# The bias of the second dense part's last product, added by VectorE while it empties the bank instead of by TensorE into it

**Profiler page.** The page is one execution under the profiler, slowest core; times in us unless marked ns, Lnnn a source line. Parts: engine busy times, 40 slices in busy tenths (PEclk is TensorE's granted clock), DMA queues, the critical chain, the costliest instruction groups (busy, mean ns, idle before and its releaser), DMA issues. The chain is left out here.

```text
span 2522.2 us, 42408 instructions
## 1 busy us (share of the span) xinstructions
PE 1899.1 (75%) x12041; PEld 1558.9 (62%) x12041; DVE 1873.4 (74%) x5168; ACT 1550.9 (61%) x3752; POOL 1569.4 (62%) x1292
## 2 busy tenths in 40 slices
PE   3488888887688888895999789996799999000675
PEld 2376776775566667684877578774488888000553
DVE  5599999999878878793899877769977776202543
ACT  0488888886667777684888777874466665000221
POOL 0888888858888888844888477731211110675587
PEclk9799999998799999997999999998899999555555
DMA  1244555544265455454677556652255544311353
GB/s 27 79 150 149 153 157 152 158 139 81 55 151 140 138 146 141 129 157 129 204 235 232 171 179 195 198 170 89 86 168 158 155 157 124 81 42 30 100 156 99
DMA packets 232922, 344.36 MB, mean 137 GB/s; under 512 B 68279, under 2 KB 86224, under 8 KB 232691
## 3 DMA queue, kind: packets, MB, share of 16 engines
q1 hardware_dynamic: 178291, 303.36, 39.2%
q0 software_dynamic: 54400, 38.30, 7.5%
HBM read 168.31 MB, written 173.55 MB: 136 GB/s over the span
## 5 line engine op out<-in xcount | busy, mean ns | idle before, releaser
L723 POOL TENSOR_TENSOR db_rs<-db_ve,half 128x4 f32<-128x4 f32 x98 | 131.2, 1339 | 424.1 <-DVE db_ve L790 423.0
L78 ACT ACTIVATE da_h<-da_x,da_nm,da_rs 128x128 f32<-128x128 f32 x784 | 322.1, 487 | 103.8 <-DVE da_nm L72 103.7
L484 POOL TENSOR_TENSOR da_rs<-da_ve,half 128x4 f32<-128x4 f32 x294 | 313.0, 1076 | 56.4 <-DVE da_ve L617 53.5
L565 PE MATMUL da_p<-ident,da_h 128*128 128x128 f32 x1176 | 175.5, 288 | 137.8 <-DVE da_x L652 109.6
L565 PEld LDWEIGHTS da_p<-ident,da_h 128*128 128x128 f32 x1176 | 139.3, 148 | 166.5 <-DVE da_h L66 115.9
L414 DVE BATCH_NORM_STATS2 da_st<-da_x 128x6 f32<-128x256 f32 x588 | 223.4, 421 | 8.7 <-DMA da_x<-in_x_dram 6.4
L770 PE MATMUL db_pa<-db_ht,w 128*128 128x512 f32 x392 | 203.2, 644 | 20.5 <-ACT db_ht L738 20.5
L99 PE MATMUL db_pa<-w,db_c1t 128*128 128x130 f32 x1568 | 209.7, 281 | 0.0
L99 PEld LDWEIGHTS db_pa<-w,db_c1t 128*128 128x128 f32 x1568 | 198.6, 197 | 9.2 <-issue 6.4
L518 ACT ACTIVATE da_ht<-da_p 128x512 f32<-128x512 f32 x294 | 169.2, 595 | 43.4 <-PE da_p L565 41.7
L78 ACT ACTIVATE db_h<-db_x,db_nm,db_rs 128x128 f32<-128x128 f32 x392 | 160.7, 484 | 36.1 <-DVE db_nm L72 36.0
(11 more groups left out here) (337 smaller groups left out, 5792.5 us busy)
## 6 DMA issues: line engine op xcount, KB each, us to landing
t<-db_g SPq DMA_DIRECT2D x97, 260.0 KB
da_x<-in_x_dram SPq DMA_DIRECT2D x98, 256.0 KB, 3.3
db_x<-t SPq DMA_DIRECT2D x98, 256.0 KB
t<-da_h SPq DMA_DIRECT2D x97, 256.0 KB
t<-da_x SPq DMA_DIRECT2D x97, 256.0 KB, 3.8
out_dram<-db_out SPq DMA_DIRECT2D x97, 256.0 KB
l_x<-dst_rows SPq DMA_DIRECT2D x50, 224.0 KB
third<-p_vs SPq DMA_DIRECT2D x25, 448.0 KB
```

Source lines behind the costliest of these rows:

```text
L78: last = act.activation(out[:, j, :], x[:, j, :], ACT.Relu, bias=nm[:, j:j + 1], scale=rs[:, j:j + 1])
L484: pool.tensor_tensor(at(RS, u)[:, :], at(VE, u)[:, :], w.half[:, 0:TG], ALU.pow).then_inc(rstd_ready[k], 1)
L565: last = pe.transpose(PS[k][:, j, :], at(H[k], u)[:, j, :], w.ident[:, :])
L723: pool.tensor_tensor(at(RS, u)[:, :], at(VE, u)[:, :], w.half[:, 0:TG], ALU.pow).then_inc(rstd_ready, 1)
```

**Old kernel.**

| what | before |
|---|---|
| time, median of 3 | 2523.3 us |
| the profiled execution, its own time | 2523.88 us |
| its span | 2522.2 us |
| mean granted TensorE clock | 0.876 |
| TensorE busy | 1899.1 us (75%) |
| VectorE busy | 1873.4 us (74%) |
| ScalarE busy | 1550.9 us (61%) |
| GpSimd busy | 1569.4 us (62%) |
| first and last start of a `db_g` copy | 1223.5 and 2129.2 us |

**Task.**

```python
h = jnp.maximum(_layernorm(x, axis=-1), 0.0)
...
x = _gat_conv(features, src, dst, W1, att_src1, att_dst1, bias1, HEADS, HID)   # 128 -> 4*64
x = act(x)                                                                     # leaky relu, 0.2
x = _gat_conv(x, src, dst, W2, att_src2, att_dst2, bias2, 1, OUT_DIM)          # 256 -> 128, + bias2
x = act(x)
return x + features
```

**Modification.**

`project_back` loses its two bias products per group and starts each tile's accumulation with the first weight product. The stage `g` moves from ScalarE to VectorE: an add of the bank and of the bias row, kept as f32 in the new tile `w.b4` (its last two columns zero). The two bf16 bias products of the sparse flow `l3` stay. All order numbers of the second stage's flows are new; those of the first stage and of the last part are as before. A line of the diff that is only "..." stands for lines left out.

```diff
 def project_back(pe, w, pa, ct):
-    for half in range(2):
-        pe.matmul(pa[:, 2 * half:2 * half + 2, 0:D + 2], w.ones[:, :],
-                  w.b4_parts[:, None, :].to_broadcast([P, 2, D + 2]), start=True, stop=False)
-        for j in (2 * half, 2 * half + 1):
-            for c in range(w.C3):
-                last = pe.matmul(pa[:, j, 0:D + 2], ct[:, c, j, :], w.w4[:, c, :], start=False,
-                                 stop=j % 2 == 1 and c == w.C3 - 1)
+    for j in range(TG):
+        for c in range(w.C3):
+            last = pe.matmul(pa[:, j, 0:D + 2], ct[:, c, j, :], w.w4[:, c, :], start=c == 0, stop=c == w.C3 - 1)
     return last
...
+    w.b4 = sb("b4", [P, D + 2])
...
-            (b4[:, :], rows(a["L3_gnn_bias2"])),
+            (w.b4[:, 0:D], rows(a["L3_gnn_bias2"])),
...
+            pool.memset(w.b4[:, D:D + 2], 0.0)
...
-    "dense_second": (24.9, 9.53, {
-        "load": 0.00, "stats": 1.29, "var": 4.00, "rstd": 19.27, "shift": 9.24, "norm": 9.96, "xh": 25.05,
-        "tr": 17.26, "turn": 17.00, "mm3": 20.64, "c1z": 22.78, "c1": 28.94, "mm4": 33.24, "g": 33.14, "l4": 41.35,
-        "final": 56.00, "keep4": 46.00, "keep": 73.02,}),
-    "l2": (2.7, 9.52, {
...
-    "p3": (310.2, 9.52, {
...
-    "q3": (585.16, 0.8, 2.0),
-    "l3": (714.1, 11.10, {
...
+    "dense_second": (63.0, 10.56, {
+        "load": 0.00, "stats": 3.64, "var": 7.79, "rstd": 22.15, "shift": 15.35, "norm": 17.41, "xh": 27.84,
+        "tr": 22.54, "turn": 24.70, "mm3": 29.37, "c1z": 30.69, "c1": 34.67, "mm4": 36.38, "g": 42.41, "l4": 59.58,
+        "final": 64.71, "keep4": 55.24, "keep": 84.20,}),
+    "l2": (42.7, 10.55, {
...
+    "p3": (378.1, 10.56, {
...
+    "q3": (687.26, 0.8, 2.0),
+    "l3": (817.3, 11.24, {
...
     @fl.on("scalar")
-        def g(u):
-            act.wait_ge(mm4_done, u + 1)
-            past(act, at(g_stored, u), 16 * (u // NS))
-            past(act, l4_ready, u + 1 - NS)
-            act.activation(at(G, u)[:, :, :], at(PA, u)[:, :, 0:D + 2], ACT.Copy).then_inc(g_ready, 1)
-
-        yield from paced(groups, plan, [(norm, "norm"), (turn, "turn"), (c1z, "c1z"), (g, "g")])
+        yield from paced(groups, plan, [(norm, "norm"), (turn, "turn"), (c1z, "c1z")])
...
     @fl.on("vector")
+        def g(u):
+            dve.wait_ge(mm4_done, u + 1)
+            past(dve, at(g_stored, u), 16 * (u // NS))
+            past(dve, l4_ready, u + 1 - NS)
+            dve.tensor_tensor(at(G, u)[:, :, :], at(PA, u)[:, :, 0:D + 2],
+                              w.b4[:, None, :].to_broadcast([P, TG, D + 2]), ALU.add).then_inc(g_ready, 1)
...
         yield from paced(groups, plan, [
-            (stats, "stats"), (var, "var"), (shift, "shift"), (c1, "c1"), (xh, "xh"), (l4, "l4"), (final, "final")])
+            (stats, "stats"), (var, "var"), (shift, "shift"), (c1, "c1"), (xh, "xh"), (g, "g"), (l4, "l4"), (final, "final")])
```

More of the change, by code:

```diff
@@ L139, in load_weights @@
     with ExitStack() as tmp:
-        w2raw, b0, b1b, b4 = (tmp.enter_context(nc.sbuf_tensor(n, [P, D], F32)) for n in ("w2raw", "b0", "b1b", "b4"))
+        w2raw, b0, b1b = (tmp.enter_context(nc.sbuf_tensor(n, [P, D], F32)) for n in ("w2raw", "b0", "b1b"))
         att = [tmp.enter_context(nc.sbuf_tensor(f"att{k}", [P, n], F32))
@@ L230, in _ @@
             link(dve.memset(lrest[:, 0, D:D + 2], 0.0))
-            link(dve.tensor_copy(lrest[:, 0, 0:D], b4[0:3, :]))
+            link(dve.tensor_copy(lrest[:, 0, 0:D], w.b4[0:3, 0:D]))
             for k in range(3):
@@ L278 @@
         "norm2": 77.08, "keep": 71.48, "store": 97.71,}),
-    "dense_second": (24.9, 9.53, {
-        "load": 0.00, "stats": 1.29, "var": 4.00, "rstd": 19.27, "shift": 9.24, "norm": 9.96, "xh": 25.05,
-        "tr": 17.26, "turn": 17.00, "mm3": 20.64, "c1z": 22.78, "c1": 28.94, "mm4": 33.24, "g": 33.14, "l4": 41.35,
-        "final": 56.00, "keep4": 46.00, "keep": 73.02,}),
[4 rows of a table removed]
-        "keep_h": 61.47,}),
-    "p3": (310.2, 9.52, {
-        "load": 7.44, "g0": 0.00, "g1": 3.80, "g2": 8.05, "g3": 12.47, "bn": 6.93, "nm": 7.59, "norm": 6.03,
-        "tr0": 10.42, "turn0": 9.12, "tr1": 13.24, "turn1": 12.09, "mm": 17.10, "save": 20.49, "keep": 21.46,
-        "store": 34.43,}),
[5 rows of a table removed]
+    "dense_second": (63.0, 10.56, {
+        "load": 0.00, "stats": 3.64, "var": 7.79, "rstd": 22.15, "shift": 15.35, "norm": 17.41, "xh": 27.84,
+        "tr": 22.54, "turn": 24.70, "mm3": 29.37, "c1z": 30.69, "c1": 34.67, "mm4": 36.38, "g": 42.41, "l4": 59.58,
+        "final": 64.71, "keep4": 55.24, "keep": 84.20,}),
[4 rows of a table added]
+        "keep_x": 58.36, "keep_h": 69.81,}),
+    "p3": (378.1, 10.56, {
+        "load": 12.23, "g0": 0.00, "g1": 8.77, "g2": 11.63, "g3": 14.12, "bn": 19.11, "nm": 21.99, "norm": 21.75,
+        "tr0": 25.24, "turn0": 26.16, "tr1": 30.63, "turn1": 30.19, "mm": 32.79, "save": 34.64, "keep": 38.50,
+        "store": 47.95,}),
[5 rows of a table added]
     "g4": 0.0,
```

**After the run.** New time over old: 1.0131, so slower.

| what | before | after |
|---|---|---|
| time, median | 2522.6 us (4 runs) | 2555.6 us (4 runs, 2552.8 to 2558.2) |
| ratio, with its 95% interval | | 1.0131 [1.0114, 1.0149] |
| the profiled execution's span | 2522.2 us | 2555.9 us |
| TensorE busy | 1899.1 us | 1881.5 us |
| VectorE busy | 1873.4 us | 1935.4 us |

The kernel is 33.0 us slower. The whole difference lies in the second stage, which grew from 964.1 to 997.5 us.

A forecast was written before the change was run, and what follows sets the result against it. The prediction saw no single limit in the 933 us second stage: VectorE and TensorE lead by turns. Its stretches, 14 - 8 + 8 - 10, gave 4 us more, raised to 7 for order and banks: 2530 us, range 2504 to 2562.

The forecast's parts named there:

- what it counted for the code: Second stage: gains and losses of its four stretches, 14 - 8 + 8 - 10, sum to 4 us more.
- The first stretch: First 293 us of the second stage, 31 groups: VectorE's work grows from 262 to 284 us, costing 14 us.
- The two stretches of TensorE: Second stage, 1500 to 1700 us and from 1900 on: TensorE loses 12 and 14 us of work, gaining 8 and 10.
- From 1700 to 1900 us: Second stage, where VectorE leads: it gains 15 us of work, in part into idle time, costing 8 us.
- The new order and a longer hold of the banks: Second stage: new order of all flows adds uncertainty, two banks held longer lean time up, from 4 to 7 us more.

**Why the prediction had the side right and the sum too small.**

The change made the kernel 33 us slower, 2522.6 to 2555.6 us, ratio 1.0131. The prediction said 2530 us with 2504 to 2562 as range, so side and range hold, and the likeliest time was 26 us too low. About 12 us of the miss lie in what it counted for the code (4 us, where 16.0 were measured with the order left as it was), and about 14 in the 3 us that it gave to the new order (17.0 measured).

The second stage is read here in five stretches, by the sparse flow that runs beside the dense one: l2; the pass, in which l2 drains and p3 fills; p3; q3; l3.

**The main cause.** Two things cost, the adds on VectorE and the new order. With the new code in the old order, the kernel took 16.0 us more than before (2537.1 against 2521.1 us): with the bias products off TensorE and nothing in their place it took 11.7 us less (2509.5 us), and the 98 adds on VectorE, 68 us of instructions, then cost 27.7 us. The other 17.0 us came with the new order of all flows of the stage. Between the traces of the new code in the old and in the new order, the pass grew from 47.2 to 62.8 us, p3's stretch by 4.7, l2's by 1.1 and the stage's two ends by 7.0 us, while q3's and l3's shrank by 10.3 and 3.1. The pass holds 8 groups of the dense flow instead of 6 and q3's stretch 17 instead of 20, so a part of the pass's growth is moved work, and no run shows what the pass costs by itself. The parts do not add up in any order of steps: with the old code the new order alone cost 36.8 us (2557.9 against 2521.1), as much as the whole change as far as the intervals can tell. In the new order the new code cost 15.5 us beside l2, and 13.2 in the old one, but l3's stretch was 23.3 us shorter with it than with the old code (285.5 against 308.8).

**The first stretch: VectorE grows from 262 to 284 us and costs 14 us.** The engine was right and the size came out, in part by luck. The prediction took the middle between VectorE keeping half of its idle time (6 us) and all of it (22). Beside l2 it kept all: the stretch is VectorE's busy time plus 12 to 14 us in the old and the new code and in either order (202.2 of 214.5 us before, 215.0 of 228.8 after). But that stretch is shorter than the 293 us of the prediction; the 22 adds in it last 15.1 us, it grew by 14.3, and in the old order the pass behind it grew by only 0.5. That this is VectorE's own time and not the bank held longer is shown by a kernel in which ScalarE still emptied the bank and VectorE added afterwards in SBUF: 13.3 us slower than before (2537.8 against 2524.5) and 228.4 us beside l2.

**The two stretches of TensorE give 8 and 10 us.** The step that failed here is the size of what TensorE loses, 12 and 14 us, taken from the products' durations of 0.28 us each. The products overlap with their neighbours: with them simply gone, TensorE's busy time fell by 1.9 us beside p3 and by 6.1 beside l3, and by 14.2 instead of 55.5 us over the five stretches. That much came back in full, 1.9 and 6.1 us, as its idle time stayed at 6.1 and 2.9 us. With the new code in the old order the two stretches gave 3.5 and 4.1 us, 7.6 where the prediction has 18. In the changed kernel p3's stretch went from 222.3 to 223.5 us and l3's from 292.7 to 285.5.

**From 1700 to 1900 us VectorE costs 8 us.** In the old order it did, 10.0 us in q3's stretch. In the new order that stretch holds 17 groups of the dense flow instead of 20, counted by ScalarE's copies of the transposed rows, and its time did not change (166.6 and 166.3 us).

**The new order and a longer hold of the banks add 3 us.** This is the term with the larger miss. The prediction named the order as a risk but worked nothing out from it. The banks cost nothing that shows: with the add out of the bank in the old order, the transposes waited 94.2 us for it, with ScalarE's copy 26.2, and the kernels were 16.0 and 13.3 us slower than before, a difference within the intervals. The order cost 17.0 us. A part of what it did stood in the order numbers: the residual's add of l2 stood 10.9 behind the leaky relu before it, where it had stood 1.4 behind, and p3's first statistics 19.11 behind the gather, where they had stood 6.93 behind. Both are about one group of the dense flow later, and the pass grew by 6.2 and 8.4 us at these two places, most of it filled with work of added dense groups. Put back by one group, with p3 moved up to match, they brought the pass from 62.8 to 48.1 us.

**What stays open.** That the pass's growth is lost time is not shown. In that last run the two dense groups went beside l3, whose order numbers were stretched for it, and l3's stretch grew by 50 us, so that the kernel took 2590.4 us. Placing the sparse flows as before beside the dense flow's new order made p3's stretch 56 us longer, and 2643.5 us in all. Why a given placing within a period costs that much was not settled, nor why the old code in the new order took 308.8 us beside l3 where the new code took 285.5. The new code in the old order was measured with one place of the add in VectorE's order only; another might cost less than 16.0 us.

**What to carry to other kernels.**

Beside l2, adds moved onto the engine that leads were paid at about their own duration: its busy time plus a nearly constant rest made up the stretch. Cut the span where the neighbours change and look for such stretches before adding up idle time over the whole. The durations of a group of products are not what TensorE gains when they go: 13.2 us of products beside p3 were 1.9 us of its busy time, and 1.9 us came back. Compare the sum of all groups with the busy time first, here 275 against 216 us, and take the products out in a run of their own to see what they are worth. When a diff also renumbers the order of instructions, price the order as a change by itself, and count the groups that each stretch holds before calling a longer stretch a loss.

**What the runs showed of the hardware that was not expected.**

The same instructions in another order moved the time from 2537.1 to 2643.5 us, although VectorE's busy time in the five stretches is nearly the same, 801.4 and 805.3 us. The kernel gives each engine one fixed order, and beside p3 both engines idled more with the same 24 groups before them: TensorE for 51.4 us instead of 6.1, VectorE for 106.7 instead of 43.6. And the removal of 13.2 us of products beside p3 lowered TensorE's busy time there only from 216.2 to 214.3 us.
